# Folding the set-up stage between attention and experts into the stages beside it

## What was changed

The third block is gone, and its work is spread over its neighbours.

- One tile `w0` holds both weight matrices of the first layer's experts. It lies in the memory of the queries and keys of the even heads (`qk0`), and SyncE loads it with two DMAs of 2.1 MB in the last head, once the last even head's scores are done. The second layer's weights have a tile `w1` of their own.
- ScalarE issues the nine small loads at the attention's start; GpSimd writes the spare pads and builds the masks there.
- VectorE works out the tables after the last softmax sums; GpSimd scatters the eight pads after its last row scatter. The attention's block ends when they have landed.
- At the start of the first experts' block ScalarE issues four DMAs of 2.1 MB each, for the whole attention output `oT` and the whole of x (`x2`), and two for the shared expert's weights (`ws`), ahead of its first copy. The second layer's attention then loads only the experts' output for each tile.
- Working tiles of the second layer's attention (`hT`, `o`, `qkT`, `v`, `sm` and others) lie in `w0`, which the experts no longer need by then.

```diff
@@ attention block, sync
                     if not beyond(h, 2, H):
                         sp.wait_ge(b_s2, 32 * h + 24)
                         load_k(h + 2, s, 0)
+                    if is_last(h, H):
+                        sp.wait_ge(b_s2, 32 * (H - 1))
+                        settle(sp, settled)
+                        sp.dma_start(w0[:, 0, :, :], w1_0).then_inc(c_w0, 16)
+                        sp.dma_start(w0[:, 1, :, :].rearrange("p e (c d) -> p e c d", c=HC), w2_0).then_inc(c_w0, 16)
@@ attention block, vector
                 inverse(last, 3)
+                dve.wait_ge(b_norm, 4 * H - 3)
+                for part in table_parts(dve):
+                    part()
+                dve.wait_ge(c_s, 16 * SMALL)
+                dve.tensor_tensor(b2x[:], b2x[:], bo_bc[:].unsqueeze(1).broadcast_to([P, E, D]), ALU.add)
@@ attention block, scalar
+                act.dma_start(b2x[:], b2_0.partition_broadcast(P)).then_inc(c_s, 16)
+                act.dma_start(bo_bc[:], bo.partition_broadcast(P)).then_inc(c_s, 16)
...
+                act.dma_start(b1c[:], b1_0).then_inc(c_s, 16)
                 act.wait_ge(b_qk[0][0], LOADS)
@@ attention block, gpsimd
+                pad_fill(pool)
+                link = chain(pool, c_m, 0)
+                link(pool.memset(mdiag[:], 1.0))
...
                 for u in range(3):
                     low_part(u, u)
...
                 sweep(H, body)
+                pad_rows(pool)
                 for s in range(2):
                     pool.wait_ge(b_sc[s], 16 * SUB * NT // 2)
+                pads_written(pool)
@@ the set-up block, removed
-            @block.sync
-            def _(sp):
-                for e in range(E):
-                    sp.dma_start(w1T[:, e, :], w1_0[:, e, :]).then_inc(c_w0, 16)
-                    sp.dma_start(w2T[:, e, :, :], w2_0[:, e, :, :]).then_inc(c_w0, 16)
-                sp.dma_start(w1T[:, 2 * E, :], sh_w1).then_inc(c_ws, 16)
-                sp.dma_start(w2T[:, 2 * E, :, :], sh_w2).then_inc(c_ws, 16)
...
@@ experts, scalar
+                    if layer == 0:
+                        half = TT // 2
+                        for u in range(2):
+                            act.dma_start(oT[:, :, u * half:(u + 1) * half],
+                                          oT_p[:, u, :].rearrange("d (t r) -> d t r", t=NT)).then_inc(c_x, 16)
+                        x2_v = x2[:].rearrange("p (t u b) d -> p u t (b d)", t=NT, u=2)
+                        for u in range(2):
+                            act.dma_start(x2_v[:, u, :, :],
+                                          x_p[:, u, :, :].rearrange("p (t b) d -> p t (b d)", t=NT)).then_inc(c_x, 16)
+                        act.dma_start(ws[:, 0, :], sh_w1).then_inc(c_ws, 16)
+                        act.dma_start(ws[:, 1, :].rearrange("p (c d) -> p c d", c=HC), sh_w2).then_inc(c_ws, 16)
                     es = [None] * (RND + 3) if layer == 1 else experts_of(act, 0)
                     copy_x(0, 0)
@@ second layer's attention, sync
                     if t >= 4:
-                        sp.wait_ge(d_wo, t - 3)
-                        settle(sp, settled)
                         sp.wait_ge(d_sum, t - 3)
                         settle(sp, settled)
-                    sp.dma_start(oT[:, q, :].rearrange("p (u r) -> p u r", u=2),
-                                 oT_p[:, :, bass.ds(t * 2 * P, 2 * P)]).then_inc(d_x[q], 16)
                     sp.dma_start(ye[:, q, :, :].rearrange("p (u b) d -> p u b d", u=2),
                                  y0_v[:, :, bass.ds(t * 2, 2), :]).then_inc(d_x[q], 16)
-                    sp.dma_start(rows_of(t).rearrange("p (u b) d -> p u b d", u=2),
-                                 x_p[:, :, bass.ds(t * 2, 2), :]).then_inc(d_x[q], 16)
```

More of the change, by code:

```diff
@@ L170, in layer_kernel @@
         bs1 = sb("bs1", [P, NB1], I32)
+        w0 = sb("w0", [P, 2, E, HID])
+        bo_bc = sb("bo_bc", [P, D])
+        b1c = sb("b1c", [P, E * HC])
+        b2x = sb("b2x", [P, E, D])
+        wqkv = sb("wqkv", [P, 3 * D])
+        bqk1 = sb("bqk1", [P, 2])
+        bv1 = sb("bv1", [P, D])
+        lnw = sb("lnw", [P, D])
+        lnb = sb("lnb", [P, D])
+        mdiag = sb("mdiag", [P, P])
+        mcross = sb("mcross", [P, P])
+        c_w0 = sem("c_w0")
+        c_w1 = sem("c_w1")
+        c_ws = sem("c_ws")
+        c_x = sem("c_x")
+        c_s = sem("c_s")
+        c_m = sem("c_m")
+        SMALL = 9
         vstack = ExitStack()
@@ L439, in blocks @@
         def blocks(pre, calls, free, start, xs, eb, bs, nb, room, ph):
-            fill = sb(pre + "fill", [P, E + SPARE, DR], F32, ph)
+            fill = sb(pre + "fill", [P, max(E, SPARE), DR], F32, ph)
             cnt = sb(pre + "cnt", [P, E], F32, ph)
@@ L460, in pad_fill @@
                 pool.memset(fill[:, :, 0:D], 0.0).then_inc(r_fill, 1)
-                pool.iota(fill[:, :, D:DR].bitcast(U32), [[P, E + SPARE], [0, 1]], base=start,
+                pool.iota(fill[:, 0:SPARE, D:DR].bitcast(U32), [[P, SPARE], [0, 1]], base=start + E * P,
                           channel_multiplier=1).then_inc(r_fill, 1)
-                pool.wait_ge(r_fill, 2 * calls + 2)
+                pool.wait_ge(r_fill, 3 * calls + 2)
                 pool.dma_start(xs[E * REG:E * REG + SPARE * P, :].rearrange("(j p) d -> p j d", p=P),
-                               fill[:, E:E + SPARE, :]).then_inc(r_dma, 16)
+                               fill[:, 0:SPARE, :]).then_inc(r_dma, 16)
             def pad_rows(pool):
+                pool.wait_ge(r_dma, 16 * (E + 1) * calls + 16)
+                settle(pool, settled)
+                pool.iota(fill[:, 0:E, D:DR].bitcast(U32), [[P, E], [0, 1]], base=start,
+                          channel_multiplier=1).then_inc(r_fill, 1)
                 pool.wait_ge(r_pad, calls + 1)
+                pool.wait_ge(r_fill, 3 * calls + 3)
+                settle(pool, settled)
                 for e in range(E):
@@ L472, in pad_rows, with pads_written @@
                         in_=fill[:, e, :], in_offset=None).then_inc(r_dma, 16)
+            def pads_written(pool):
                 pool.wait_ge(r_dma, 16 * (E + 1) * (calls + 1))
@@ L477, in table_parts, with pad_numbers @@
                 last = end[(E.bit_length() - 1) % 2]
-                def block_counts():
+                def pad_numbers():
                     dve.wait_ge(r_lane, calls + 1)
@@ L482, in block_counts @@
                     dve.tensor_copy(pad[:], padf[:]).then_inc(r_pad, 1)
+                def block_counts():
                     link(dve.tensor_tensor(cnt[:], free[:], region[:], ALU.subtract))
@@ L520, in block_starts @@
                     link(dve.tensor_tensor(bs[:], bsf[:], ebf[:], ALU.add))
-                return block_counts, block_experts, block_starts
-            return pad_fill, pad_rows, table_parts
+                return pad_numbers, block_counts, block_experts, block_starts
+            return pad_fill, pad_rows, pads_written, table_parts
         with ExitStack() as ph:
-            qk = sb("qk", [KROWS, 2, 2, T], BF16, ph)
+            qk0 = w0[0:KROWS, :, :, :].rearrange("p a e h -> p (a e h)").bitcast(BF16)\
+                .rearrange("p (a t) -> p a t", a=2)
+            qk1 = sb("qk1", [KROWS, 2, T], BF16, ph)
+            qk = [qk0, qk1]
             GM = 4 * BG
@@ L583, in layer_kernel @@
             LOADS = 2 * NPART * 16
+            room = Ex[:, 0, :, :].rearrange("p q b -> p (q b)")[:, 0:3 * NB0 * E + E * NS * TOPK]
+            pad_fill, pad_rows, pads_written, table_parts = blocks("r0", 0, rows0, T, xs0_d, eb0, bs0, NB0, room, ph)
             oT_v = oT_d.rearrange("(n d) (h g c q) -> n d g c h q", d=DK, g=NBG, c=BG, h=2)
@@ L595, in load_q @@
                     for j in range(NPART):
-                        sp.dma_start(qk[j:KROWS:NPART, s, 0, u * HT:(u + 1) * HT],
+                        sp.dma_start(qk[s][j:KROWS:NPART, 0, u * HT:(u + 1) * HT],
                                      qs_d[:, bass.ds(h, 1), u * HT:(u + 1) * HT].squeeze(1))\
@@ L602, in load_k @@
                         r = NPART * DK * i
-                        sp.dma_start(qk[r:r + NPART * DK, s, 1, u * HT:(u + 1) * HT],
+                        sp.dma_start(qk[s][r:r + NPART * DK, 1, u * HT:(u + 1) * HT],
                                      ks_v[bass.ds(h, 1), :, u * HT:(u + 1) * HT].squeeze(0))\
@@ L665, in s1_group @@
                         ins = nc.tensor.matmul(pA[:, c, :],
-                                               qk[:, s, 1, kc * HT + tok:kc * HT + tok + P],
-                                               qk[:, s, 0, qh * HT + tok:qh * HT + tok + P],
+                                               qk[s][:, 1, kc * HT + tok:kc * HT + tok + P],
+                                               qk[s][:, 0, qh * HT + tok:qh * HT + tok + P],
                                                start=True, stop=True)
@@ L883, in body @@
                             evac(h - 1, j // 2, 1)
```

(94 more changed lines are left out.)

## The computation

```python
xn = layernorm(x)
# layer 0: attention whose softmax runs over the batch axis, 16 heads; and top-1 routing over 8 experts
scores = einsum('bqhd,bkhd->hbqk', Q, K); attn = softmax(scores, axis=1)
heads  = einsum('hbqk,bkhd->bqhd', attn, V)
x = x + heads @ Wo.T + bo + sum_e where(top1 == e, relu(xn @ w1[e].T + b1[e]) @ w2[e].T + b2[e], 0)
xn = layernorm(x)
# layer 1: banded linear attention with a layer norm; a shared expert and top-2 of 8 experts
scores = (q @ k.T / scale) * band_mask
x = x + layernorm(scores @ v) * ln_w + ln_b + shared(xn) + sum_e gate_e * (silu(xn @ w1_1[e].T) @ w2_1[e].T)
```

## Where the time went without the edit

| | us |
|---|---|
| median of 3 runs (lowest to highest) | 1665.6 (1663.96 to 1668.93) |
| the profiled execution, its span | 1672.59, 1670.8 |
| TensorE busy in the span | 1396.0 (84%) |
| VectorE | 1103.3 (66%) |
| GpSimd | 1050.8 (63%) |
| ScalarE | 723.8 (43%) |

### Its profile

The page is one execution under the profiler, slowest core; times in us unless marked ns, Lnnn a source line. Parts: engine busy times, 40 slices in busy tenths (PEclk is TensorE's granted clock), DMA queues, the critical chain, the costliest instruction groups (busy, mean ns, idle before and its releaser), DMA issues. The chain is left out here.

```text
span 1670.8 us, 41334 instructions
## 1 busy us (share of the span) xinstructions
PE 1396.0 (84%) x14738; PEld 1089.6 (65%) x14739; DVE 1103.3 (66%) x1865; ACT 723.8 (43%) x1565; POOL 1050.8 (63%) x763
## 2 busy tenths in 40 slices
PE   7849999999999999996199958888788579999970
PEld 5636666666666666663199947766566479999970
DVE  5558999999999999994466636644632423333329
ACT  7715555555555555553044415622232234444430
POOL 7714888888888888888344434554775634444440
PEclk9959999999999999998599978978998889999995
DMA  7963333333333333310733344210111022222218
GB/s 228 304 179 78 83 92 90 88 89 84 84 84 86 85 84 84 84 27 16 191 102 90 90 131 138 65 34 29 45 43 37 32 59 66 66 66 66 63 55 296
DMA packets 113325, 155.16 MB, mean 93 GB/s; under 512 B 18080, under 2 KB 84896, under 8 KB 108576
## 3 DMA queue, kind: packets, MB, share of 16 engines
q1 hardware_dynamic: 88352, 115.03, 25.4%
q0 software_dynamic: 13600, 28.45, 5.3%
q10 hardware_dynamic: 11232, 9.73, 1.8%
HBM read 95.33 MB, written 57.82 MB: 92 GB/s over the span
## 5 line engine op out<-in xcount | busy, mean ns | idle before, releaser
L913 POOL TENSOR_TENSOR V<-Ex,R 128x4096 f32<-128x4096 f32 x64 | 475.8, 7434 | 74.2 <-DVE R L793 74.1
L871 ACT ACTIVATE Ex<-pB 128x512 f32<-128x512 f32 x512 | 303.7, 596 | 267.9 <-PE pB L682 259.6
L771 DVE TENSOR_REDUCE mg<-pA 128x128 f32<-128x2048 f32 x128 | 288.8, 2256 | 10.8 <-PE pA L665 10.8
L787 DVE TENSOR_REDUCE Z<-Ex 128x64 f32<-128x2048 f32 x128 | 290.7, 2273 | 3.3 <-ACT Ex L871 3.1
L682 PEld LDWEIGHTS pB<-qk 72*128 72x128 bf16 x2048 | 157.4, 97 | 123.1 <-issue 1.4
L1067 POOL DMA_INDIRECT y_d<-x1yb,x1xb x136 | 131.0, 963 | 152.9 <-DVE x1yb L1182 76.5
L682 PE MATMUL pB<-qk 72*128 72x128 bf16 x2048 | 198.7, 219 | 0.0
L677 PE MATMUL pB<-mh,identb 128*128 128x512 bf16 x512 | 197.2, 385 | 0.2
L677 PE MATMUL pB<-ml,identb 128*128 128x512 bf16 x512 | 194.0, 379 | 0.0
L692 PE MATMUL pO<-V,Vh 128*8 128x128 f32 x4096 | 161.5, 278 | 14.0 <-POOL V L913 14.0
L665 PE MATMUL pA<-qk 72*128 72x128 bf16 x2048 | 140.6, 223 | 36.9 <-DVE mg L771 36.9
(11 more groups left out here) (259 smaller groups left out, 2283.8 us busy)
## 6 DMA issues: line engine op xcount, KB each, us to landing
qk<-qs_d SPq DMA_DIRECT2D x96, 192.0 KB
qk<-ks_d SPq DMA_DIRECT2D x96, 192.0 KB
x1xb<-xs_d SPq DMA_DIRECT2D x136, 64.5 KB
f_ye<-y_d SPq DMA_DIRECT2D x16, 512.0 KB, 4.3
qs_d<-parts SPq DMA_DIRECT2D x16, 384.0 KB, 3.3
ks_d<-parts SPq DMA_DIRECT2D x16, 384.0 KB, 3.2
x0xb<-xs_d SPq DMA_DIRECT2D x72, 64.5 KB
xn_d<-xn SPq DMA_DIRECT2D x16, 258.0 KB, 3.3
```

The source lines that it names most:

```text
L771: dve.tensor_reduce(mg[:, :, g], pA[:].rearrange("p b q -> p q b"), AX.X, ALU.max).then_inc(b_red, 1)
L787: dve.tensor_reduce(Z[:, q], Ex[:, j, q, :], AX.X, ALU.add).then_inc(b_sum, 1)
L871: act.activation(Ex[:, j, :, BG * g:BG * (g + 1)], pB[:, g % 2, :, :].rearrange("p b q -> p q b"), ACT.Exp).then_inc(b_exp, 1)
L913: pool.tensor_tensor(En[:, j % 2, :, :].rearrange("p b q -> p q b"), Ex[:, j, :, :], R[:, j % 2, :].unsqueeze(2).broadcast_to([P, P, B]), ...
```

## Timing with the edit

Slower: a run takes 0.58% more time than it did.

After the change the kernel takes 1677.04 us (median of 17 runs, 1666.87 to 1684.56) against 1666.37 us before (17 runs, 1654.81 to 1677.02): a ratio of 1.0058, 95% interval 1.0037 to 1.0079, so slower by 0.6%. The profiled execution after the change has a span of 1675.5 us.

The account below looks back on a forecast made before the run. The prediction took the kernel, where the change acts, to be bound by a chain, not an engine's throughput. ScalarE's later first copy (+10 us) and the second layer's attention (-3) gave +7, or 1672 us, range 1649 to 1682.

Parts of the forecast that it names:

- the hold: Experts' start: a full queue holds ScalarE 26 us while it issues 8.9 MB; first copy about 836 us, 10 later.
- when the hold begins: Attention's end: last scatter at 790.1 us, plus 10.6 for eight pads and 7.6 for their landing, gives 808.3 us.
- the second layer's attention: Its first add, which waited 5.35 us for three loads, waits for one, gaining about 3 us.
- The sum: Whole kernel: 10 us lost before the experts' first copy, 3 gained in the second attention, +7 us, 1672 us.
- The other side: Experts' start: long issues do not hold ScalarE, so 13 and 3 us are saved, about 1650 us; faster 0.38.

## Looking back

### Why the prediction was right

It said 1672 us, slower by about 7 us; measured were 1677.04 against 1666.37 us. The main cause of the slowdown is the one it named: ScalarE, which must make the first copy of the experts' stage, first issues 8.9 MB of transfers, and its full queue takes them only as earlier ones are finished. The issues ran from 815.59 to 840.09 us, 24.5 us, and the first copy came at 841.58 instead of 826.38. With the four long issues taken out and x and the attention output loaded tile by tile as before, the kernel took 1659.25 us, 0.46% under the kernel before (interval 0.24 to 0.69%); with the same bytes issued in 32 slices between the copies it took 1659.59. So the hold alone turns a gain of some 8 us into a loss of some 10. Moved to SyncE, the long issues left ScalarE's first copy at 822.39 us and held SyncE's third load of rows instead.

- **Right: the hold.** The prediction took all 8.9 MB but 2 MB, which may wait in the queue, at 264 GB/s: 26 us, and 2 more for ScalarE's registers. Measured were 24.5 and 1.5. That a full queue holds its engine rested on one row, a weight issue of 2.65 us where a free queue took 0.45; the trace after the change bears it out.
- **How the queue held ScalarE.** The four long issues, of 2.1 MB in 1 KB pieces each, took 0.38, 1.94, 8.16 and 7.46 us, so an issue's own bytes do not set its time. By the DMA records the first three transfers were finished at 825.85, 832.93 and 838.96 us, and the three held issues (the two of x and the first of the shared weights) ended at 826.13, 833.62 and 839.61: each 0.3 to 0.7 us after the transfer two places ahead of it was finished. In the meantime SyncE issued seven loads on its own queue in 7.33 us, as in the run without the long issues. The prediction's 2 MB and 264 GB/s were near for the end of the hold: 6.9 MB had then moved on ScalarE's queue, at 280 GB/s (319 with SyncE's loads), and 2.0 MB still waited. Earlier about 4 MB had waited, so the 2 MB was in part luck. The Trainium skill, "DMA: Bandwidth & Descriptors", section "Issuing engines are not separate DMA queues", calls the time on the sequencer to initiate a DMA "usually small relative to the DMA itself". Here it was not: the six issues took 24.5 us, and their transfers were all finished 30.8 us after the first issue began; the first shared weight matrix, 256 KB, took 5.95 us to issue behind the long ones and 0.33 us without them.
- **Mis-sized: when the hold begins.** The prediction put the attention's end at 808.3 us, from its last scatter, eight pads and their landing; it was 815.59. Of these 7.3 us, 4.4 are an attention that ends later. Most of that is a term the prediction put at nothing: the nine small loads that the change moved to the attention's start delayed the first head's keys, so that TensorE waited 4.11 us for them. With these loads put behind the keys the wait was 0.41 us, and the attention as short as before (671.8 us against 675.2 with the change, from routing to the last normalisation; 671.5 before). The other 2.9 us are the chain of the pads: 0.8 for a longer last scatter, 1.0 for the iota now in front of the pads, 0.8 for the pads and 0.3 for their landing. The longer scatter (1.81 us, not 1.01) began while VectorE's table instruction was running its last 1.02 us; in all five runs with the tables there it took 1.80 or 1.81. That the tables cause it is likely, and no run has moved them away.
- **Left out: a little comes back.** The experts' stage from its first copy took 157.2 us instead of 160.0 (157.9 without the long issues). The cause stays open.
- **Right: the second layer's attention.** The first add waited 2.65 us instead of 5.35, a gain of 2.7 us where 3 were forecast.
- **The sum.** 15.2 - 2.8 - 2.7 = +9.7 us by the stages of the traces, +10.7 by the medians, where 10 - 3 = +7 were forecast. (The whole traces lie 4.7 us apart: the second layer's attention was another 5.6 us shorter in the one after the change, which no run ties to the change.) That the sum came this close is in part luck: the hold begins 7.3 us later than forecast, against which it and the register reads are 2.0 us shorter and 2.8 us come back that were not in the sum. The range, 1649 to 1682 us, also held the time without a hold; what speaks for the mechanism is the two runs without it.
- **The other side.** It said that without the hold the time would be about 1650 us. Without it the kernel took 1659 us: the later end of the attention and of the pads stays, and the first copy comes at 821.18 us, not at 813.3 (5.25 us after the pads have landed, where 5 were allowed).

### What to carry to other kernels

Issuing a DMA occupies the engine that issues it, and long ones ahead of that engine's first work on the critical path hold the work back while the queue is full (here 24.5 us of issues, and a first copy 20.4 us later). Slices between the work cost the engine as many microseconds of issuing, 19.5, but delayed no first copy. Moving the long issues to SyncE, which loads the rows, only moved the hold; an engine that nothing waits for was not tried. When a stage is dissolved into its neighbours, ask at both ends what its loads will run beside; nine small loads cost 3.5 us because they ran beside the loads of the first operands of the next stage.

### What the runs showed of the hardware

Two instructions of VectorE's tables, put under GpSimd's last two normalisations, ran far longer than in the kernel before. The timeline of after, GpSimd's normalisations and scatters and these two instructions:

```profile
777.88 7.19 POOL L976 TENSOR_TENSOR V<-Ex,R 128x4096 f32<-128x4096 f32 x1
...
780.36 4.74 DVE L507 TENSOR_SCALAR r0padf<-rows,r0lanes 128x8 f32<-128x8 f32 x1
...
785.16 1.01 POOL L983 DMA_INDIRECT xs_d<-xr,idx  x1
...
785.46 8.93 DVE L512 TENSOR_TENSOR Ex<-r0cnt,thr 128x1024 f32<-128x1024 f32 x1
786.19 7.18 POOL L976 TENSOR_TENSOR V<-Ex,R 128x4096 f32<-128x4096 f32 x1
```

The same two in the kernel before, the first beside a memset of GpSimd:

```profile
797.60 1.79 POOL L460 MEMSET r0fill<- 128x2048 f32 x1
797.69 1.74 DVE L481 TENSOR_SCALAR r0padf<-rows,r0lanes 128x8 f32<-128x8 f32 x1 [21.66 <-POOL r0lanes L458]
...
799.74 1.22 DVE L485 TENSOR_TENSOR c_room<-r0cnt,thr 128x1024 f32<-128x1024 f32 x1
```

The second, 1.22 us long before, lasts 8.93: it ends at 794.39 us, 1.02 after GpSimd's normalisation ends at 793.37. The first ends at 785.10, 0.03 after the normalisation it ran beside; before, it ended 0.04 after the memset, so its 1.74 us there was not its time alone either. The pads' numbers, which the first works out, were ready 11 us before the first pad and held nothing up; the second's last 1.02 us fall on the row scatter that was 0.8 us longer, which is on the path to the pads.

The Trainium skill, "SBUF — State Buffer", section "SBUF: two separate sides", says that GpSimd shares a pair of ports with VectorE (of VectorE's instructions, those in certain fast modes, and those with two inputs in SBUF where GpSimd reads SBUF too), and that the one that starts first holds the pair for its whole instruction while the other is blocked. The second instruction, which has two inputs, agrees in that one waits for the other's end, 8.93 us against 1.22. That the first to start holds the pair these rows do not show: VectorE's row begins 0.73 us before the normalisation's, while GpSimd's scatter of 785.16 us was still running.

With the long transfers on SyncE's queue, the next load of rows on it took 11 us from the start of its issue (839.00) to its use (850.13), of which 5.2 were the issue itself. The first load of rows in the kernel after the change took 6.0 us (816.59 to 822.58) while the long transfers ran on the other engine's queue, and 3.8 us (816.93 to 820.70) with them gone.
